# Rearranging the in-order queues of five engines and the transpose of the attention output in an early-fusion kernel

## The diff under test

The turn of the output (a transpose by matmuls against the identity) was two runs of six matmuls, one for each half, with `intra` between them; it becomes one run of twelve that goes round the four quadrants, and the second half's output goes to columns 256 to 447 of the first scores bank, which adjoins `bankV` now. It waits for the scores of the step to be read, and the next group's first scores wait for the turned output to be copied. TensorE's order after `make_k` becomes: state and `inter` of chunk 2, `cumulate`, `intra` of chunk 2, `turn_k`, `project`. ScalarE copies `ktok` ahead of the squares. VectorE does `tt` at the front of the next step, the second statistics ahead of `k`, and `vp` and `ms` at the end. GpSimd's order is changed to match.

```diff
...
         y = ring("y", [P, TILES, D])
 
         bankX = ps("bankX", [P, 512])
-        bankV = ps("bankV", [P, 512])
+        bankVS = ps("bankVS", [P, 3, 512])
+        bankV = bankVS[:, 0, :]
+        bankS = bankVS[:, 1:3, :]
         bankST = ps("bankST", [P, 2, 512])
-        bankS = ps("bankS", [P, 2, 512])
         bankN = ps("bankN", [P, 2, 512])
         xqk_ps = bankX[:, 0:GT]
         v_ps = bankV[:, 0:TILES * VD].rearrange("p (t n) -> p t n", t=TILES)
...
         nd_ps = bankN[:, :, 0:ND]
         nd_he = nd_ps.rearrange("p b (t n) -> p b t n", n=W1E)
         st_ps = bankST[:, :, 0:SB]
-        oT_ps = bankV[:, 0:GT]
+        oT_ps = bankVS[:, 0:2, HB * C:HB * C + TILES * C]
         o_ps = bankV[:, 0:GT].rearrange("p (t n) -> p t n", t=TILES)
         sum_ps = bankST[:, 0, 0:QKVD]
         row_ps = {n: bankST[:, 1, a:a + w] for n, (a, w) in ROW.items()}
...
         s_sc, s_A, s_nd, s_on, s_st, s_S, s_oTps, s_oT, s_ops, s_osq = (
             sem(n) for n in ("scores_ready", "A_masked", "sums_ready", "norm_steps", "state_added", "state_copied",
                              "oT_product", "oT_copied", "o_product", "o_read"))
-        s_open, s_inter, s_turned = sem("sums_opened"), sem("earlier_chunks_added"), sem("first_half_turned")
+        s_open, s_inter = sem("sums_opened"), sem("earlier_chunks_added")
         s_vc, s_qfirst = sem("v_copied"), sem("first_q_blocks")
         s_ms, s_rr, s_t, s_h2, s_st2, s_rn2, s_y = (
             sem(n) for n in ("mean_square", "rms_inverse", "scaled", "h2_ready", "stat2_steps", "rn2_steps",
...
                     pe.wait_ge(s_qbd[r], 16 * HB * (g // GROUPS + 1))
                 if T > 0:
                     pe.wait_ge(s_A, T)
+                if j == 0 and g > 1:
+                    pe.wait_ge(s_oT, g - 1)
                 for hh in (0, 1):
                     ch = slice(C * hh, C * hh + C)
                     for half in (0, 1):
...
                                        stop=True, skip_group_check=True)
                 mm.then_inc(s_st, 1)
 
-            def turn(g, half):
-                if half == 0:
-                    pe.wait_ge(s_on, 2 * g + 2)
-                    if g > 0:
-                        pe.wait_ge(s_t, g)
-                    if g + 2 < N_GROUPS:
-                        pe.wait_ge(s_vc, g + 3)
-                else:
-                    pe.wait_ge(s_turned, g + 1)
+            def turn(g):
+                pe.wait_ge(s_on, 2 * g + 2)
+                if g > 0:
+                    pe.wait_ge(s_t, g)
+                if g + 2 < N_GROUPS:
+                    pe.wait_ge(s_vc, g + 3)
+                if g + 1 < N_GROUPS:
+                    pe.wait_ge(s_A, TILES * (g + 2))
                 for j in range(TILES):
                     for hh in (0, 1):
-                        x0 = P * j + C * half
-                        rw = rows_of(half, hh)
-                        mm = pe.matmul(oT_ps[C * hh:C * hh + C, x0:x0 + C], on[g % GROUPS][rw, half, j, :],
-                                       cst_of["ident"][rw, rw], start=True, stop=True, skip_group_check=True)
-                mm.then_inc(s_oTps if half else s_turned, 1)
+                        for half in (0, 1):
+                            rw = rows_of(half, hh)
+                            mm = pe.matmul(oT_ps[C * hh:C * hh + C, half, C * j:C * j + C],
+                                           on[g % GROUPS][rw, half, j, :], cst_of["ident"][rw, rw], start=True,
+                                           stop=True, skip_group_check=True)
+                mm.then_inc(s_oTps, 1)
 
             def project(g):
                 if g == 0:
...
                     add_state(c, 1)
                     inter(c, 1)
                     scores(c, 2)
-                if old:
-                    turn(m, 0)
                 if cur:
                     intra(c, 1)
                 if old:
-                    turn(m, 1)
+                    turn(m)
                 if new:
                     make_k(n)
+                if c == -1:
                     cumulate(n)
-                if c == -1:
                     image_h(1)
                 if cur:
                     add_state(c, 2)
                     inter(c, 2)
+                if new and c >= 0:
+                    cumulate(n)
                 if c == 0:
                     pe.wait_ge(s_clip, 2)
                     image_h(2)
+                if cur:
+                    intra(c, 2)
+                if new:
+                    turn_k(n)
                 if old:
                     project(m)
-                if new:
-                    turn_k(n)
-                if cur:
-                    intra(c, 2)
                 if new:
                     scores(n, 0)
 
...
                     act.activation(L[r][:, :, :], er[r][:, :, :], ACT.Ln, scale=0.1, bias=base[:, 0:1]).then_inc(s_L, 1)
                 if old:
                     act.wait_ge(s_oTps, m + 1)
-                    act.activation(oT[mr][:, :], oT_ps, ACT.Copy).then_inc(s_oT, 1)
+                    act.activation(oT[mr][:, :].rearrange("p (j b l) -> p b j l", j=TILES, b=2),
+                                   oT_ps.rearrange("p b (j l) -> p b j l", j=TILES), ACT.Copy).then_inc(s_oT, 1)
                 if new:
                     act.wait_ge(s_kps, n + 1)
                     act.activation(ek[r][:, :], xqk_ps, ACT.Exp, bias=minus_one[:, 0:1]).then_inc(s_ke, 1)
                     act.wait_ge(s_clip, n + 1)
                     act.activation(vp[r][:, :, :, E], cc[r][:, :, :], ACT.Exp, scale=-1.0).then_inc(s_dk, 1)
+                    act.wait_ge(s_ktps, n + 1)
+                    act.activation(ktok[r][:, :, :], xqk_ps.rearrange("p (t n) -> p t n", t=TILES),
+                                   ACT.Copy).then_inc(s_kt, 1)
                 if old:
                     act.wait_ge(s_ops, m + 1)
                     for j in range(TILES):
                         ins = act.activation(sq[j][:, :], o_ps[:, j, :], ACT.Square, accum_out=ss[mr][:, j:j + 1])
                     ins.then_inc(s_osq, 1)
                 if new:
-                    act.wait_ge(s_ktps, n + 1)
-                    act.activation(ktok[r][:, :, :], xqk_ps.rearrange("p (t n) -> p t n", t=TILES),
-                                   ACT.Copy).then_inc(s_kt, 1)
                     relu_scores(n, 0)
 
         @block.vector
...
             image_out(0, h[0][:, 0:1, :])
             dve.wait_ge(s_himg, 1)
 
+            def ahead_statistics(a):
+                dve.wait_ge(s_hload[a % H_RING], loaded(a))
+                statistics(stat[a % GROUPS], mv[a % GROUPS], ve[a % GROUPS], s_stat, a, h[a % H_RING], LN_EPS)
+
             for c in STEPS:
                 n, m, a = c + 1, c - 1, c + 2
                 new, cur, old, ahead = 0 <= n < N_GROUPS, 0 <= c < N_GROUPS, 0 <= m < N_GROUPS, a < N_GROUPS
-                r, mr, ar = n % GROUPS, m % GROUPS, a % GROUPS
+                r, mr = n % GROUPS, m % GROUPS
                 e = c - 2
+                done, er_ = 0 <= e < N_GROUPS, e % GROUPS
                 if cur:
                     copy_state(c, 0)
-                if 0 <= e < N_GROUPS:
-                    dve.wait_ge(s_h2, e + 1)
-                    statistics(stat2[e % GROUPS], mv2[e % GROUPS], ve2[e % GROUPS], s_st2, e, h2[e % GROUPS], LN_EPS)
+                if done:
+                    dve.wait_ge(s_rr, e + 1)
+                    for j in range(TILES):
+                        ins = dve.scalar_tensor_tensor(tt[er_][:, j, :], o_ps[:, j, :], rr[er_][:, j:j + 1],
+                                                       scale[:, :], ALU.mult, ALU.mult)
+                    ins.then_inc(s_t, 1)
+                if ahead and cur:
+                    ahead_statistics(a)
                 if new:
                     dve.wait_ge(s_qe, n + 1)
                     dve.scalar_tensor_tensor(q[r][:, :], eq[r][:, :], 1.0, xqk_ps, ALU.min, ALU.max).then_inc(s_q, 1)
...
                     dve.tensor_scalar(eu[r][:, :, :], ez[r][:, :, :], 1.0, None, ALU.add).then_inc(s_lam, 1)
                     dve.wait_ge(s_lam, 2 * n + 1)
                     dve.reciprocal(er[r][:, :, :], eu[r][:, :, :]).then_inc(s_lam, 1)
-                if ahead:
-                    dve.wait_ge(s_hload[a % H_RING], loaded(a))
-                    statistics(stat[ar], mv[ar], ve[ar], s_stat, a, h[a % H_RING], LN_EPS)
+                if ahead and not cur:
+                    ahead_statistics(a)
                 if c == -2:
                     fold_weights()
                     split_output_bias()
...
                         dve.wait_ge(s_before, 3 * n + j)
                         dve.tensor_tensor(before[r][:, j, :], before[r][:, j - 1, :], L[r][:, j - 1, :],
                                           ALU.add).then_inc(s_before, 1)
+                if done:
+                    dve.wait_ge(s_h2, e + 1)
+                    statistics(stat2[er_], mv2[er_], ve2[er_], s_st2, e, h2[er_], LN_EPS)
+                if new:
```

(42 more changed lines are left out.)

## What the kernel has to compute

```python
xn = layernorm(h)
q, k, v = split(xn @ qkv_w.T + qkv_b)
q = (elu(q) + 1) / 4 ;  k = elu(k) + 1
lam = 0.9 + 0.1 * sigmoid(xn @ decay_w.T + decay_b)
cum = clip(cumsum(log(lam)), -50, 50)           # along the sequence
k, q = k * exp(-cum), q * exp(cum)
num = q . cumsum(k v^T) ;  den = q . cumsum(k) + 1e-6
o = (num / den) @ out_w.T + out_b
t = o * rsqrt(mean(o * o) + 1e-8) * norm_scale
h2 = h + t
y = h2 + layernorm(h2)                           # what is stored
```

## Baseline

| what | before |
|---|---|
| median of 3 runs | 301.84 us |
| the profiled execution's own time, and its span | 300.14 us, 298.4 us |
| TensorE matmul busy (PE) | 248.8 us, 83% |
| TensorE weight load busy (PEld) | 186.5 us, 63% |
| VectorE busy (DVE) | 187.4 us, 63% |
| ScalarE busy (ACT) | 154.3 us, 52% |
| GpSimd busy (POOL) | 175.7 us, 59% |
| mean granted TensorE clock | 0.971 |
| chain that ended last, by engine | PE 65%, DVE 14%, ACT 11%, issue 4% |
| GpSimd, mean of one: pow for `rn2` (L816), `y` (L824, three a step), pow for `rr` (L839) | 862, 455, 855 ns |
| VectorE, mean of one: `tt` (L792, three a step) | 345 ns |

### One profiled run, no edit

One profiled execution on the slowest core, in us unless ns is written; L12 is line 12 of the kernel. 1 busy time (PEld: TensorE's weight loads), 2 busy tenths in 40 slices (PEclk: granted clock), 3 DMA queues, 4 the chain that ended last, 5 costly groups with the idle time before them and its releaser, 6 DMA issues.

```text
span 298.4 us, 13730 instructions
## 1 busy us (share of the span) xinstructions
PE 248.8 (83%) x5750; PEld 186.5 (63%) x5750; DVE 187.4 (63%) x841; ACT 154.3 (52%) x443; POOL 175.7 (59%) x326
## 2 busy tenths in 40 slices
PE   3777998889889889889988988988988898897530
PEld 1545676667667666666767766766776676675520
DVE  2646746676667667577667666766767766665431
ACT  3264465655556555565555655655655555564210
POOL 6033314766775676586577577567658756753553
PEclk9999999999999999999999999999999999999855
DMA  5700101202211221221221122122022022101111
GB/s 171 205 0 21 46 32 37 82 32 55 81 50 40 78 62 37 70 65 47 56 82 44 45 80 57 43 69 80 22 65 81 26 63 81 43 24 53 29 26 26
DMA packets 26306, 17.20 MB, mean 58 GB/s; under 512 B 3458, under 2 KB 25602, under 8 KB 26244
## 3 DMA queue, kind: packets, MB, share of 16 engines
q1 hardware_dynamic: 26244, 16.32, 19.4%
HBM read 6.47 MB, written 4.72 MB: 38 GB/s over the span
## 4 chain that ended last, share of the span: by engine, by line
PE 65%; DVE 14%; ACT 11%; issue 4%; POOL 2%; DMA 2%; SPq 1%; POOLq 0%; DVEq 0%; ACTq 0%
PE bankN L398 8%; PE bankS L341 8%; PE bankX L476 7%; PE bankX L480 6%; PE bankV L435 6%; PE bankV L448 5%; PE bankV L468 5%; ACT sq L613 5%; ACT ek L607 4%; DVE k L767 4%; PE bankST L417 4%; DVE on L785 3%; PE bankV L445 3%; PE bankN L365 2%; PE bankN L382 2%
## 5 line engine op out<-in xcount | busy, mean ns | idle before, releaser
L580 ACT ACTIVATE A<-bankS 128x512 f32<-128x512 f32 x72 | 43.0, 597 | 38.0 <-PE bankS L346 38.0
L398 PE MATMUL bankN<-vp,A 64*64 64x17 f32 x2304 | 48.1, 206 | 0.0
L398 PEld LDWEIGHTS bankN<-vp,A 64*64 64x64 f32 x2304 | 43.6, 134 | 5.9 <-issue 3.9
L341 PE MATMUL bankS<-qbd,k 64*64 64x256 f32 x576 | 45.2, 382 | 0.0
L678 DVE BATCH_NORM_STATS2 stat<-h 128x6 f32<-128x128 f32 x144 | 31.2, 272 | 22.2 <-POOL h L841 22.2
L816 POOL TENSOR_TENSOR rn<-ve,minus_half 128x3 f32<-128x3 f32 x24 | 20.7, 862 | 33.9 <-DVE ve L686 33.9
L834 POOL TENSOR_SCALAR xn<-h,rn 128x128 f32<-128x128 f32 x72 | 38.9, 553 | 2.5
L829 POOL TENSOR_TENSOR rn<-ve,minus_half 128x3 f32<-128x3 f32 x24 | 21.0, 876 | 29.3 <-DVE ve L686 29.3
L841 POOL TENSOR_TENSOR h<-h,tt 128x384 f32<-128x384 f32 x24 | 24.1, 1005 | 23.6 <-DVE tt L792 23.6
L839 POOL TENSOR_TENSOR rr<-ms,minus_half 128x3 f32<-128x3 f32 x24 | 20.5, 855 | 23.3 <-DVE ms L779 23.3
L824 POOL TENSOR_SCALAR y<-h,sc,rn 128x128 f32<-128x128 f32 x72 | 31.8, 455 | 2.4
(11 more groups left out here) (114 smaller groups left out, 546.4 us busy)
## 6 DMA issues: line engine op xcount, KB each, us to landing
result<-y SPq DMA_DIRECT2D x48, 96.0 KB
qbd<-q SPq DMA_DIRECT2D x92, 48.0 KB, 1.9
h<-in_txt SPq DMA_DIRECT2D x32, 96.0 KB, 2.6
h<-in_txt SPq DMA_DIRECT2D x16, 64.0 KB, 2.6
pix<-in_patches SPq DMA_DIRECT2D x1, 512.0 KB, 7.3
h<-himg SPq DMA_DIRECT2D x7, 64.0 KB, 2.0
pix<-in_patches SPq DMA_DIRECT2D x1, 384.0 KB, 5.6
wts<-in_weights SPq DMA_DIRECT2D x1, 324.0 KB, 4.9
```

The source lines that it names most:

```text
L341: pe.matmul(sc_ps[C * half:C * half + C, hh, :], k[r][ch, x0:x0 + C], qbd[r][ch, :, x0:x0 + C], start=True, stop=False, skip_group_check=True)
L398: mm = pe.matmul(nd_ps[rows_of(half, hh), half, c0:c0 + W1E], A[j][tok, hh, h4, :], vp[r][tok, j, HB * hh + h4, :], start=False, stop=(h4 ...
L580: act.activation(A[j][:, :, :, :].rearrange("p b h l -> p b (h l)"), sc_ps, ACT.Relu).then_inc(s_A, 1)
```

## Expected

TensorE, busy 83% of the span, was taken to bound the steady steps. Waits -25, turn -6 and its new wait +5 gave -26 us; with a fifth coming back, -21 us from 301.8: 281 us, range 271 to 292.

## Measured

The kernel now needs 13.6% more time.

The changed kernel takes 341.85 us (median of 4 runs, 341.47 to 345.22) against 302.02 us: a ratio of 1.136 by the means of the runs, with a 95% interval of 1.127 to 1.145. It is 13.6% slower, where 7% faster had been forecast.

What follows compares the result with a forecast made beforehand.

Steps and rivals of the forecast that it cites:

- TensorE's waits: `project` for the clipped decay (15.2 us), `open_sums` for the output (5.0), `cumulate` for the prefix (4.9): all 25 us removed.
- a fifth of the gain: VectorE and GpSimd have less slack in shorter steps; new waits there turn -26 us into -21 us.
- Its rival, 310 us: VectorE behind `tt`, waiting for GpSimd's `rr`: late second statistics bring 1.4 us to `make_v` each step; slower by over 1%: 0.05.
- 6 us of gain from four quadrants: TensorE's turn: twelve matmuls in about 0.42 us instead of 0.67, 0.25 us a step over 24 steps.
- 5 us of new wait: TensorE's turn waits until the last scores are read: about 0.2 us a step.

## Afterwards

### Why the prediction was wrong

**The main cause.** The change takes TensorE's idle time away and closes a ring through the load queue that costs far more. It put the first statistics of group `c+2` ahead of q on VectorE, so TensorE's `make_k` waits behind a load; and it put y behind those same statistics, on VectorE (second statistics behind the decay's prefix) and on GpSimd (y behind `xn`). SyncE issues in order, the store of y first and then the next load. So each step's load waited for y, y for this step's statistics, and the next step's statistics for that load: 12.8 us a round, where a step had taken 10.7. Eighteen rounds took 229.8 us (first statistics from 66.30 to 296.11), eighteen steps of the kernel before 193.0 us (q from 62.59 to 255.59): 36.8 of the 41.7 us by which the traced span grew (298.4 to 340.1 us). VectorE stood 47.6 us for loads. With only the loads issued ahead of the store the kernel took 289.05 us instead of 341.85; with y cut free of the first statistics (these back behind the decay, the second ones right behind `tt`, y ahead of `xn`), the load still behind the store, 298.36 us. Either cut opens the ring. Moving only the first statistics back behind the decay left the ring closed through GpSimd, and the kernel took 332.52 us (one run). The same exchange of load and store in the kernel before changed nothing (302.25 us): the order was harmless there because y came early.

The Trainium skill says that DMA engines do not wait on semaphores and that any such wait happens on the issuing sequencer before dispatch (DMA: Bandwidth & Descriptors, "Anatomy of one DMA — SWDGE (gpsimd) path"). The trace agrees: the store's 87.7 us of waiting for y stand on SyncE's queue, and the loads are issued only behind them. The same page advises to issue a DMA early and to wait on its semaphore late ("Rules for kernel authors"). The changed kernel left the load where it was in the program, and lost that all the same, since an instruction ahead of it had become late.

**The step that failed.** The prediction summed only TensorE's waits and the turn, and allowed a fifth of the gain (5 us) to come back as new waits. It looked at the order of the engines that the diff edits, and never at SyncE, whose program the diff does not touch. It so put at nothing, without a reason, the wait of the moved statistics for their load. SyncE's instructions wait for y and `h2`, and both moved, so the load moved too: that wait measured 47.6 us on VectorE, and with the loads issued first the kernel was 53 us shorter. Its rival, 310 us, was wrong too: it held that `tt`, waiting for GpSimd's `rr`, would hold up VectorE. That wait was 6.9 us in the changed kernel and 7.0 us in the 289.05 us kernel, so it does not explain the difference between the two.

**What held: the waits of TensorE.** Of 25.1 us that were to go (project for the clipped decay 15.2, the opening of the sums for the output 5.0, the decay sums for their prefix 4.9), 1.7 were left with the loads issued first, all of it in the last of the three: 23.4 gone.

**What was mis-sized: the turn.** The prediction gave it 6 us of gain from four quadrants and 5 us of new wait. By the trace it took 0.58 us against 0.67, 2 us over 24 steps, and its wait for the last scores was 8.2 us. So it loses about 6 us by the trace; putting the old turn back won 2.9 to 3.7 us. The size came from a misread row: in the chain of the kernel before, `add_state` stands as x8 in 0.28 us and was taken for eight matmuls, but its source issues four (two halves, two groups of heads), each with two records, just as the twelve matmuls of the turn are x24. In records the same proportion gives 0.84 us and not 0.42, a loss of about 4 us where a gain of 6 was forecast. The wait was forecast as 0.2 us a step and measured 0.36, since another 0.14 us lay between the end of the reading and the turn (146.40 to 146.54 us in the chain with the loads first).

**What the sum would have been.** -23.4 (waits) - 2.2 (turn) + 8.2 (its wait) + 1.3 (a new wait for k) = -16 us; with the ring open the kernel was 13 us faster by the medians, 10.5 us between the two profiled executions (300.14 and 289.66 us). The remaining 3 to 5 us were not traced; TensorE's matmul rows were 2.0 us longer there than before (250.8 against 248.8 us). The forecast of 281 us was therefore 8 us off in its own terms (289.05 us), and 53 us off by the ring.

**The clock.** TensorE's granted clock averaged 0.878 against 0.971, with falls to half speed, the 1.2 GHz level, which the kernel before did not show in its steady steps. Windows of the changed kernel (length; busy us of PE, PEld, DVE, ACT and POOL; granted clock as a share of full speed; DMA share; GB/s):

```profile
168.00:169.00 1.00, 0.58 (x24) 0.47 (x24) 0.00 (x0) 0.15 (x1) 0.00 (x0) 1.00 0.33 91
169.00:170.00 1.00, 0.00 (x0) 0.00 (x0) 0.95 (x6) 0.00 (x0) 0.00 (x0) 1.00 0.00 0
170.00:171.00 1.00, 0.17 (x1) 0.17 (x2) 0.93 (x6) 0.00 (x0) 0.60 (x1) 1.00 0.00 0
171.00:172.00 1.00, 1.00 (x10) 0.36 (x10) 0.67 (x5) 0.77 (x3) 0.82 (x3) 0.76 0.03 10
172.00:173.00 1.00, 1.00 (x36) 0.91 (x34) 0.97 (x7) 0.45 (x1) 0.95 (x3) 0.50 0.27 97
```

TensorE stood still for 1.96 us, up to 170.83, while VectorE waited for the load and then made q, and its clock fell afterwards. This follows from the ring: opening the ring at either place gave 0.969 and 0.972. How much of the 53 us is the clock was not measured apart. By the chain it is not most of it: TensorE's matmul rows are 27.8 us longer than with the loads first (278.6 against 250.8 us), but of the chain's pieces from 50 to 290 us only 23.0 us of 240 are TensorE's at either level, so most of that lies beside the chain.

### What to carry to other kernels

When the order of an engine changes, follow the semaphores into the queues whose program did not change: a load behind a store inherits every delay of what the store waits for. Look for rings: where the thing that a load feeds comes ahead of the thing that the store before that load waits for, each step costs the whole round, however idle the engines are. Issue loads that need nothing ahead of stores that wait, and check both orders before sizing the waits that a reordering takes away.

### What the runs showed of the hardware that was not expected

Half-speed phases of TensorE appeared in a kernel in which its matmul rows are busy 82% of the span, against 83% before: the share over the span hides standstills such as the one of 1.96 us that ended at 170.83, after which the granted clock went to 0.76 and 0.50. The turn's twelve matmuls (24 records) on four quadrants took 0.58 us, where the two runs on two quadrants at a time had taken 0.29 and 0.38 us, next to other matmuls: twice the quadrants gave 13% here, not half (17% if the three records that the row of 0.29 us leaves out, 0.03 us, are counted).
